# A fused adaLN block: transposes by VectorE blocks and memory, zero-padded matmul operands, and the router later in the tile

**Trace summary.** How to read it: one execution, slowest core, us unless ns; L and a number is a source line. 1 busy time by engine, 2 the same in 40 slices (tenths; PEclk the granted TensorE clock), 3 DMA queues, 4 the chain that set the end, 5 groups by cost and what they waited for, 6 DMA issues and landing times.

```text
span 1338.8 us, 21921 instructions; the slowest of 8 cores (1332.9 to 1338.8 us)
## 1 busy us (share of the span) xinstructions
PE 1284.1 (96%) x7789; PEld 745.4 (56%) x7789; DVE 804.9 (60%) x1854; ACT 305.9 (23%) x465; POOL 51.1 (4%) x98
## 2 busy tenths in 40 slices
PE   7897878899999999999999999999999999999998
PEld 1221534565756566665646575666666565656574
DVE  2536377665666767576656666675757666666421
ACT  1211241511212121312122121213131212122220
POOL 1011001000000000000000000000000000000000
PEclk9988989999999999999999999999999999999999
DMA  8899999647466564646475747646464647573544
GB/s 287 295 238 198 205 189 220 173 132 220 134 184 171 144 174 146 168 138 192 118 236 150 220 134 174 186 140 175 142 187 130 198 118 209 134 220 104 176 133 157
DMA packets 129405, 235.87 MB, mean 176 GB/s; under 512 B 80419, under 2 KB 80823, under 8 KB 124818
## 3 DMA queue, kind: packets, MB, share of 16 engines
q1 hardware_dynamic: 114992, 180.73, 45.4%
q0 software_dynamic: 13248, 53.16, 17.7%
q10 hardware_dynamic: 1058, 0.58, 0.2%
HBM read 211.03 MB, written 25.24 MB: 176 GB/s over the span
## 4 chain that ended last, share of the span: by engine, by line
PE 72%; DMA 14%; DVE 8%; issue 2%; ACT 1%; DVEq 1%; SPq 1%; POOL 0%; ACTq 0%; POOLq 0%
PE ps L696 27%; PE ps L676 26%; PE ps L556 4%; DMA w2r<-W2T 4%; DMA xs<-wmod 3%; PE ps L726 3%; PE ps L650 3%; PE ps L653 3%; DMA w2r<-w2bf_scr 3%; PE ps L621 2%; DMA w2bf_scr<-w2r 2%; DMA h1t<-xnb 1%; DVE h2k L899 1%; DVE tmp L897 1%; DVE st L802 1%
## 5 line engine op out<-in xcount | busy, mean ns | idle before, releaser
L696 PE MATMUL ps<-w2r,hid 128*128 128x512 bf16 x2016 | 450.5, 381 | 18.5 <-DMA w2r<-W2T 16.1
L676 PE MATMUL ps<-h2t,w1t 128*128 128x256 bf16 x4096 | 461.8, 273 | 1.8 <-ACT h2t L1204 1.3
L676 PEld LDWEIGHTS ps<-h2t,w1t 128*128 128x128 bf16 x4096 | 396.6, 98 | 62.5 <-issue 9.8
L696 PEld LDWEIGHTS ps<-w2r,hid 128*128 128x128 bf16 x2016 | 195.8, 98 | 257.8 <-issue 32.6
L1322 ACT ACTIVATE hid<-ps 128x512 bf16<-128x512 f32 x256 | 152.6, 597 | 405.3 <-PE ps L676 405.3
L829 DVE TENSOR_SCALAR h1t<-h1t,sacol 128x256 bf16<-128x256 bf16 x128 | 34.3, 343 | 120.4 <-DMA h1t<-xnb 104.8
L859 DVE TENSOR_TENSOR tmp<-ps,bsb 128x256 f32<-128x256 f32 x32 | 13.6, 425 | 131.8 <-ACT bsb L1298 131.8
L802 DVE BATCH_NORM_STATS2 st<-xs 128x6 f32<-128x512 f32 x128 | 79.1, 681 | 10.8 <-DMA xs<-x 6.6
L1304 ACT ACTIVATE hls<-ps 128x512 f32<-128x512 f32 x32 | 19.1, 598 | 204.6 <-PE ps L653 200.8
L650 PE MATMUL ps<-wgc,h2t 128*128 128x512 bf16 x256 | 61.7, 384 | 3.0 <-ACT h2t L1204 2.0
L653 PE MATMUL ps<-ut,h2t 128*128 128x512 bf16 x256 | 61.0, 381 | 0.0
(11 more groups left out here) (234 smaller groups left out, 961.0 us busy)
## 6 DMA issues: line engine op xcount, KB each, us to landing
w2r<-w2bf_scr SPq DMA_DIRECT2D x240, 512.0 KB, 5.1
xs<-x POOLq DMA_DIRECT2D x32, 512.0 KB, 7.0
out<-xs POOLq DMA_DIRECT2D x30, 512.0 KB, 3.1
w2r<-wmod SPq DMA_DIRECT2D x12, 1024.0 KB, 9.1
xs<-wmod SPq DMA_DIRECT2D x12, 1024.0 KB, 10.4
w1t<-W1T POOLq DMA_DIRECT2D x8, 1024.0 KB, 45.9
w2r<-W2T POOLq DMA_DIRECT2D x16, 512.0 KB, 17.7
w2bf_scr<-w2r SPq DMA_DIRECT2D x16, 512.0 KB, 8.9
```

The costliest lines, as they stand in the source:

```text
L676: mm = pe.matmul(psap[:, 2 + p % 2, T * j:T * (j + 1)], w1t[:, grp, c, o:o + 128], h2t[:, t % 2, c, :], start=(c == 0), stop=(c == 7))
L696: mm = pe.matmul(bout[g][h], hid[:, w % 2, 2 * i + j, 128 * g:128 * (g + 1)], w2r[:, k % 4, j, 512 * h:512 * (h + 1)], start=(w == 0 and i ...
```

**Timings so far.**

| | before |
|---|---|
| median of 3 runs | 1340.62 us (1339.95 to 1343.0) |
| profiled execution | 1339.86 us, span of its slowest core 1338.8 us |
| TensorE busy | 1284.1 us (96%) |
| VectorE busy | 804.9 us (60%) |
| ScalarE busy | 305.9 us (23%) |
| chain that ended last | TensorE 72%, DMA 14%, VectorE 8% |
| waits of TensorE from 250 to 1320 us that the profile names | 5.7 us |
| VectorE idle for the DMA transpose of `xnb` | 104.8 us in 13 times |
| granted TensorE clock | 1.00 from 280 us to the last slice |

**Computes.**

```python
h = _layernorm(x, axis=-1) * (1 + ca) + sa
# attn: spectral filter along the features, 24 bits per token, Golay correction
x1 = jnp.fft.ifft(jnp.fft.fft(h, axis=-1) * filt, axis=-1).real
bits = (jax.nn.sigmoid(x1 @ W_el + b_el) > 0.5).astype(jnp.float32)
x = x + ga * (x1 + _golay_correct(bits) @ W_le + b_le)
h = _layernorm(x, axis=-1) * (1 + cb) + sb
# ffn: two dense products and a router that picks 8 of 512
r = jnp.clip(_layernorm(h, ln_g, ln_b) @ router_W.T + router_b, -10.0, 10.0)
phi, idx = jax.lax.top_k(jax.nn.softplus(r), 8)
Z = phi / (S_sum + EPS) * jnp.tanh(S_sum)          # S_sum: sum of phi
h_lat = jnp.einsum('nd,nkd->nk', h, _unit_rows(raw_U)[idx])
dyn = jnp.einsum('nk,nkd->nd', h_lat * Z, _unit_rows(raw_V)[idx]) * gamma
x = x + gb * (gelu(h @ W1.T) @ W2.T + dyn)
```

**Modification.** Three things. The matmuls with 24, 25 or 12 rows or columns get operands of 128 by 128, padded with zeros. The DMA transposes become four steps: VectorE transposes blocks of 32 x 32, SyncE stores the tile to memory in device DRAM and loads it back with the blocks in their places, and ScalarE (for `h2t`, `zt`) copies into the final layout; `h1t` is kept in block order. The router of tile n moves on TensorE: half 0 from ahead of the third group of the second product to behind it, half 1 into the middle of the last group. VectorE clips both halves ahead of `v_uv`. Some semaphores of the setup are merged, and the DVE statistics of the second norm follow each half.

```diff
-    mwel = A("mwel", [128, 8, 24], BF16)
+    mwel = A("mwel", [128, 8, 128], BF16)
-    h1t = A("h1t", [128, 8, T], BF16)
+    h1t = A("h1t", [128, 8, 8, 32], BF16)
-    wlp = A("wlp", [25, 512], BF16)
-    wlq = A("wlq", [25, 512], BF16)
-    corr = A("corr", [25, T], BF16)
-    syn = A("syn", [12, T], BF16)
+    wlp = A("wlp", [128, 512], BF16)
+    wlq = A("wlq", [128, 512], BF16)
+    corr = A("corr", [128, T], BF16)
+    syn = A("syn", [128, T], BF16)
-    ht_sb = A("ht_sb", [24, 12], BF16)
-    ones12 = A("ones12", [12, 12], BF16)
+    ht_sb = A("ht_sb", [128, 128], BF16)
+    ones12 = A("ones12", [128, 128], BF16)
...
-            mm = pe.matmul(pLAT, mwel[:, k, :], uv[:, k, :], start=(k == 0), stop=(k == 7))
+            mm = pe.matmul(pFULL, mwel[:, k, :], uv[:, k, :], start=(k == 0), stop=(k == 7))
-        pe.matmul(pSYN, ht_sb[:], corr[0:24, :], start=True, stop=True).then_inc(S["syn_mm"], 1)
+        pe.matmul(pFULL, ht_sb[:], corr[:], start=True, stop=True).then_inc(S["syn_mm"], 1)
-        pe.matmul(pWS, ones12[:], syn[:], start=True, stop=True).then_inc(S["ws_mm"], 1)
+        pe.matmul(pFULL, ones12[:], syn[:], start=True, stop=True).then_inc(S["ws_mm"], 1)
...
             for p in range(12, 16 if nxt else 14):
                 pe_w1(pe, t, p)
-            if nxt:
-                pe_route(pe, n, 0)
             pe_w2(pe, t, 2)
...
             if nxt:
+                pe_route(pe, n, 0)
+                pe_w2(pe, t, 3, (0, 2))
                 pe_route(pe, n, 1)
-                pe_w2(pe, t, 3)
+                pe_w2(pe, t, 3, (2, 4))
                 pe_dyn(pe, t)
...
+    def blocks_in(scr, g, width, b4):
+        run = width // 4
+        return AP(scr, g * 128 * width + b4 * run, [[width, 32], [32 * width, 4], [1, run]])
+
+    def h1_store(sp, t):
+        for g in range(2):
             sp.wait_ge(S["xn_c"], 2 * t + g + 1)
-            sp.dma_start_transpose(out=h1t[:, :, 128 * g:128 * (g + 1)], in_=xnb[:, g, :]).then_inc(S[f"h1t{g}"], 16)
+            if t > 3:
+                sp.wait_ge(S[f"h1t{g}"], 64 * (t - 3))
+            sp.dma_start(out=xt_h[g], in_=xnb[:, g, :]).then_inc(S[f"xst{g}"], 16)
+
+    def h1_load(sp, t):
+        sp.wait_ge(S["uv_c"], t)
+        for g in range(2):
+            sp.wait_ge(S[f"xst{g}"], 16 * (t - 2))
+            for b4 in range(4):
+                sp.dma_start(out=h1t[32 * b4:32 * (b4 + 1), 4 * g:4 * (g + 1), :, :].rearrange("p a c j -> p a (c j)"),
+                             in_=blocks_in(xt_h, g, E, b4)).then_inc(S[f"h1t{g}"], 16)
...
+    def v_blocks(v, out, nat, n):
+        return v.transpose(out.rearrange("p (b c j) -> p c b j", b=4, c=n), nat.rearrange("p (c b j) -> p c b j", b=4, c=n))
...
+                nat = tmpb[:, E * g:E * (g + 1)]
+                v.tensor_scalar(nat, xs[:, slot(t, g), :], mv[:, 0, g, 0:1], rst[:, 0, g:g + 1],
+                                ALU.subtract, ALU.mult)
...
+                v_blocks(v, xnb[:, g, :], nat, 8).then_inc(S["xn_c"], 1)
...
                 v_clip(v, n, 0)
+                v_clip(v, n, 1)
                 if m < NT:
                     v_uv(v, m)
-                v_clip(v, n, 1)
                 v_top(v, n)
...
+    def a_h2t(act, n, g):
+        if g == 0:
+            act.wait_ge(S["out_mm"], 2 * n - 2)
+        act.wait_ge(S[f"h2t{g}"], 64 * (n - 1))
+        act.activation(h2t[:, n % 2, :, 128 * g:128 * (g + 1)].rearrange("p c (a j) -> p a c j", a=4),
+                       h2k[:, g, :].rearrange("p (a c j) -> p a c j", a=4, c=8), AF.Copy).then_inc(S["h2t_c"], 1)
```

More of the change, by code:

```diff
@@ L84, in build_nc @@
     w2s_h = nc.dram_tensor("w2bf_scr", [HID, E], BF16, kind="Internal")
+    xt_h = nc.dram_tensor("xt_scr", [2, 128, E], BF16, kind="Internal")
+    ht_h = nc.dram_tensor("ht_scr", [2, 128, E], BF16, kind="Internal")
+    zt_h = nc.dram_tensor("zt_scr", [2, 128, NB], BF16, kind="Internal")
     bcs_h = nc.dram_tensor("bc_scr", [4 * 4 * E], F32, kind="Internal")
@@ L169, in build_nc @@
     nnst = h2k[:, 1, 0:896]
+    tmpb = tmp.ap().bitcast(BF16)
     extb = zt.ap().rearrange("p a b -> p (a b)")[0:32, 0:96]
@@ L209, in sync_program @@
             wmod_load(sp, i)
[L210 to L213, removed]
+        row_store(sp, 0, 2, "gate_ga", 1, "rows_d")
+        row_store(sp, 2, 3, "row_c", 4, "rows_d")
+        row_store(sp, 1, 4, "row_c", 5, "rows_e")
+        row_store(sp, 3, 5, "gate_gb", 1, "rows_e")
         for t in range(NT):
             if t:
-                z_transpose(sp, t)
+                z_store(sp, t)
             for w in range(4):
@@ L223, in sync_program @@
                         w2_load(sp, 16 * t + l)
-                if w == 1 and 0 < t and t + 1 < NT:
-                    h2_transpose(sp, t + 1)
+                if w == 1 and t:
+                    z_load(sp, t)
+                if w == 2 and 0 < t and t + 1 < NT:
+                    h2_store(sp, t + 1, 0)
+                    h2_load(sp, t + 1, 0)
+                    h2_store(sp, t + 1, 1)
+                    h2_load(sp, t + 1, 1)
                 if w == 2 and t == TPB - 2:
@@ L237, in sync_program @@
                 if w == 3 and 0 < t and t + 2 < NT:
-                    h1_transpose(sp, t + 2)
+                    h1_store(sp, t + 2)
+                    h1_load(sp, t + 2)
             if t + 1 < NT:
@@ L280, in z_transpose, with h2_load, z_store @@
+    def h2_load(sp, t, g):
+        sp.wait_ge(S[f"hst{g}"], 16 * (t - 1))
+        for b4 in range(4):
+            sp.dma_start(out=h2k[32 * b4:32 * (b4 + 1), g, :].rearrange("p (a r) -> p a r", a=4),
+                         in_=blocks_in(ht_h, g, E, b4)).then_inc(S[f"h2t{g}"], 16)
+    def z_store(sp, t):
         for g in range(2):
-            if g == 0:
-                sp.wait_ge(S["out_mm"], 2 * t)
             sp.wait_ge(S["z_c"], 2 * t + g + 1)
-            sp.dma_start_transpose(out=zt[:, :, 128 * g:128 * (g + 1)], in_=zk[:, g, :]).then_inc(S[f"zt{g}"], 16)
+            sp.dma_start(out=zt_h[g], in_=zk[:, g, :]).then_inc(S[f"zst{g}"], 16)
@@ L286, in w2_store, with z_load @@
+    def z_load(sp, t):
+        for g in range(2):
+            sp.wait_ge(S[f"zst{g}"], 16 * t)
+            for b4 in range(4):
+                sp.dma_start(out=zk[32 * b4:32 * (b4 + 1), g, :].rearrange("p (a r) -> p a r", a=4),
+                             in_=blocks_in(zt_h, g, NB, b4)).then_inc(S[f"zt{g}"], 16)
     def w2_store(sp, l):
@@ L304, in gpsimd_program @@
         x_load(pool, 0)
-        pool.dma_start(out=ht_sb[:], in_=hth[:]).then_inc(S["ht_d"], 16)
+        pool.wait_ge(S["cst_c"], 1)
+        pool.dma_start(out=ht_sb[0:24, 32:44], in_=hth[:]).then_inc(S["ht_d"], 16)
         pool.dma_start(out=lnbc[:], in_=lnbh[:]).then_inc(S["lnb_d"], 16)
@@ L405, in pe_first @@
         pe.wait_ge(S["gate_gb"], 1)
-        pe.wait_ge(S["bcsb_c"], 2)
+        pe.wait_ge(S["bc_c"], 6)
         pe_bcast(pe, 5, 4)
@@ L470, in pe_setup @@
         pe.wait_ge(S["cst_d"], 112)
-        pe.wait_ge(S["row_sa"], 1)
-        pe.wait_ge(S["row_ca"], 1)
+        pe.wait_ge(S["row_c"], 1)
+        pe.wait_ge(S["row_c"], 2)
         for k in range(16):
@@ L502, in pe_setup @@
         pe_lat(pe, 0)
-        pe.wait_ge(S["row_cb"], 1)
-        pe.wait_ge(S["bcga_c"], 2)
+        pe.wait_ge(S["row_c"], 4)
+        pe.wait_ge(S["bc_c"], 2)
         pe_bcast(pe, 3, 2)
         pe_syn(pe, 0)
-        pe.wait_ge(S["row_sb"], 1)
+        pe.wait_ge(S["row_c"], 5)
         pe_bcast(pe, 4, 4)
@@ L642, in pe_route @@
         else:
-            pe.wait_ge(S[f"h2t{g}"], 16 * (n - 1))
+            pe.wait_ge(S["h2t_c"], 2 * n + g + 1)
             if g == 0:
@@ L659, in pe_w1 @@
         if t == 0 and p < 2:
-            pe.wait_ge(S["bccb_c"], 2)
+            pe.wait_ge(S["bc_c"], 4)
             pe.wait_ge(S["h2t_c"], 2)
@@ L683, in pe_w2 @@
         elif w == 0:
-            pe.wait_ge(S["bcgb_c"], 2)
-            pe.wait_ge(S["row_gb"], 1)
+            pe.wait_ge(S["bc_c"], 8)
+            pe.wait_ge(S["row_c"], 6)
         pe.wait_ge(S["gelu"], 16 * t + 4 * w + 4)
@@ L722, in pe_dyn @@
             else:
-                pe.wait_ge(S[f"zt{g}"], 16 * t)
+                pe.wait_ge(S["zt_c"], t + 1)
             for k in range(4):
@@ L803, in v_moments, with v_norms @@
         v.drain()
+        v_norms(v, k)
+    def v_norms(v, k):
         for g in range(2):
@@ L813, in v_norm1 @@
         for g in range(2):
[L814 to L819, removed]
+            if t < 3:
+                if t:
+                    v.wait_ge(S["h1_mm"], 2 * t)
+                v.tensor_scalar(xnb[:, g, :], xs[:, slot(t, g), :], mv[:, 0, g, 0:1], rst[:, 0, g:g + 1],
+                                ALU.subtract, ALU.mult).then_inc(S["xn_c"], 1)
+            else:
+                nat = tmpb[:, E * g:E * (g + 1)]
+                v.tensor_scalar(nat, xs[:, slot(t, g), :], mv[:, 0, g, 0:1], rst[:, 0, g:g + 1],
+                                ALU.subtract, ALU.mult)
+                if t == 3:
```

(105 more changed lines are left out.)

67 lines of the change are left out of this document (32 added, 35 removed).

**Outcome.** Run time went up by 1.7%.

| | before | after |
|---|---|---|
| median | 1341.31 us | 1364.06 us (8 runs, 1359.19 to 1368.25) |
| ratio after / before | | 1.0171, 95% interval 1.0152 to 1.0191 |
| span of the slowest core in the profiled execution | 1338.8 us | 1361.2 us |
| mean granted TensorE clock of that core | 0.985 | 0.975 |
| waits of TensorE for `uv`, from 250 us on | 0.7 us | 23.5 us |

The change makes the kernel 1.7% slower. A ratio compares the means of the executions outside a slower state of the chip into which any kernel falls now and then, while a median counts all executions, so the two can differ by some tenths of a percent.

What follows compares the result with a forecast made beforehand. The prediction took TensorE's own work to bound the kernel from the second tile on. From 1340.6 us it took 19 for shape changes and 2 for scattered waits, added 2 of waiting: 1321 us, range 1310 to 1337.

Steps and rivals of the forecast that it cites:

- the forecast's term for `uv`: Ahead of the latent product: uv ready at 769 against a start at 769.37 us, no slack, perhaps some tenths of waiting per tile.
- Changes of operand shape cost 0.1 us each, 14 per tile, 19 us in all.: TensorE matmuls: zero-padded operands remove eight changes in the convolution halves and six around latent, syndrome and weight; 19 us saved.
- The second `xnb` would be complete 10.9 us ahead of the latent product.: VectorE: four block transposes ahead move the second normalized tile's completion from 754.25 to about 758.5 us; latent product at 769.37.
- Store and load would take 5 to 6 us: Trip of the normalized tile through memory: 5 to 6 us, against 8.5 us before to the landed transpose.
- The affine step and the butterflies: VectorE work between the landed transpose and uv: 4.6 us.
- The later router leaves time for the other transposes, and 2 or 3 us of scattered waits go.: Router order on TensorE, with an earlier first clip-to-top chain: may remove 2 or 3 us of scattered waits.
- The way to the other side: Two memory trips take 8 to 9 us, uv 2.5 to 3 us late in 13 tiles: 1355 us; slower 0.14.

**Why the prediction was wrong.**

The forecast was 1321 us and faster; measured were 1364.06 us and 1.7% slower. The main cause is that `uv`, which opens each tile on TensorE, comes about 2 us late in nearly every tile: TensorE waits 23.5 us for it on the slowest core, against 0.7 us before, and runs at half clock for about 3 us behind five of these twelve waits. With the transposes of `xnb` alone back on DMA these waits were gone and the kernel took 1330.31 us; with those of `h2k` and `zk` back instead, they were 5.8 us and it took 1321.77 us. There is a second loss: the waits for the W2 ring rose from 2.4 to 9.9 us.

The step that failed is the forecast's term for `uv`: it put the trip of `xnb` through memory (the store, its landing, the loads and theirs, from `xnb` complete to `h1t` there) at 5 to 6 us in every tile, had `uv` ready just in time, and allowed 2 us of waiting in all, where 22.8 us came. The trip took 5.9 to 13.2 us, 7.5 in the median, and the room, from `xnb` complete to TensorE free for the next tile, was 1 us smaller than forecast. In its steps:

- **Changes of operand shape cost 0.1 us each, 14 per tile, 19 us in all.** Right in kind and nearly in size. The padding alone gave 1326.0 us against 1341.35 us, and took a tile without waits from 71.92 to 70.49 us, which is 20 us over 14 tiles; of the difference, 3.2 us are seen as longer waits for the W2 ring on the slowest core. The Trainium skill, on the page "TensorEngine Tiling (Array Packing)", section "Key Properties", says that a change of the tiling mode drains TensorE. The 0.1 us at each change would fit that, as would their end with full operands; that the hold is such a drain is not shown.
- **The second `xnb` would be complete 10.9 us ahead of the latent product.** In the tile read it was 9.9 us ahead (406.66 less 396.74), and 9.8 to 10.3 us in nine of 13 tiles. A block transpose took 1.25 us for 128x1024, near the upper end of the forecast's 0.8 to 1.3 us; the four ahead of this point took 5.0 us, where the sum had 4.25.
- **Store and load would take 5 to 6 us** (the sum used 5.9). In the tile read they took 7.1 us: 2.2 us until the second store had landed, 1.8 us to issue the four loads behind it, one after another on SyncE, 3.2 us for the last one to land, less a little overlap. The affine step and the butterflies took the 4.6 us of the forecast. So 9.9 us of room stand against 7.1 + 4.6 = 11.7 us, 1.8 us late, where the forecast had 0.4 us to spare: 1.2 us of the difference are the trip, 1.0 us the room. Two more runs show both parts. With VectorE's block transposes of `h2k` and `zk` kept but their trips replaced by DMA transposes, the trip of `xnb` was 5.9 to 6.0 us in eight of 13 tiles, inside the forecast, and `uv` was still 0.5 to 0.8 us late in them. Without those block transposes as well the room was 12.1 to 12.5 us, and nine of 13 tiles did not wait. The Trainium skill, on the page "DMA: Bandwidth & Descriptors", section "Anatomy of one DMA — SWDGE (gpsimd) path", puts a fixed part of about 2.0 us on each DMA, mostly the receipt from the target memory. That section is on GpSimd's path; on SyncE's the shortest of the stores and loads of `xnb` took 1.8 us to land and the median 2.4 us, which is near it.
- **The later router leaves time for the other transposes, and 2 or 3 us of scattered waits go.** Wrong in sum. The waits for the syndrome bits (2.1 us) went, but those for the W2 ring rose from 2.4 to 9.9 us. The trip of `h2k` stands in SyncE's order: store, wait, load, twice, some 9 us in which no W2 load can be issued. The four W2 loads then go out as one batch of 2 MB, in some tiles too late for their own group and always ahead of the store of `xnb`. Leaving out VectorE's block transposes of `h2k` and `zk` with the trips kept gained nothing (ratio 1.0192, against 1.0171 for the whole change), since the store then came closer behind the batch and the trip of `xnb` grew to 11.1 us in the median; taking the trips out with the block transposes kept left no ring wait and a ratio of 0.9984.
- **Not in the sum: the clock.** Behind a wait of 2.03 us the granted clock was 0.50 until about 413 us, and 32 matmuls took 5.03 us in place of 3.5. This came behind five of the twelve waits for `uv` on the slowest core and cost 1.7 us each time. Over the execution, 2.5% of 1361.2 us were withheld against 1.5% of 1338.8 us, that is 34 less 20, 14 us.
- **The way to the other side** (trips of 8 to 9 us, `uv` 2.5 to 3 us late in 13 tiles, 1355 us, with 0.14 for slower) had the right mechanism. It overstated the delay of a tile, which was 0.4 to 3.3 us and 2.0 in the mean of twelve, and lacked the half clock and the ring.

The terms close on the slowest cores: 22.8 us more for `uv`, 7.5 us more for the ring, 14 us of clock, less 14 x 1.43 = 20 us of padding and 2.6 us of other waits that went, make 21.7 us; the spans differ by 22.4 us.

**What to carry to other kernels.**

Where a step is to fit into the room ahead of a consumer, write the room and every leg of the chain beside each other, the issue time of each DMA among them; a round trip through memory is a store, a wait, the issues and a landing, and the same one took 5.9 to 13.2 us here, longer where a batch of other loads stood right ahead of it. A wait that an in-order issuing engine makes in the middle of its stream delays all that stands behind it, and the loads that it holds back come as a batch in front of the next urgent one. Part a change that has several pieces: here the padding alone gave 1.2%, the padding with the new order, `xnb` by blocks and memory and the other transposes by DMA 1.5%, and two more transposes by the same method turned that into a loss of 1.7%.

**What the hardware showed that was not expected.**

- A matmul of 25 rows among matmuls of 128 costs 0.1 us going in and 0.1 us coming out (0.32 us in place of 0.21); filled up with zero rows it takes what any matmul of 128 rows and 512 columns takes there.
- A halt of TensorE of 2.0 us, in a kernel that otherwise keeps it busy, was followed by about 3 us at the 1.2 GHz level. Another of 3.84 us (waiting for W2) was too: 16 matmuls of 512 columns took 6.3 us (843.85 to 850.19) in place of 3.5. But behind one of 3.30 us at 336 us the next 32 matmuls ran at full speed (336.88 to 340.38, 3.5 us), so the length of the halt alone does not decide. Of the twelve halts for `uv` on that core five were followed by the lower level (2.03, 2.25, 2.86, 2.46 and 2.75 us), and seven were not, among them those of 3.30 and 2.76 us.
- Issuing one of the loads by SyncE takes 0.30 to 0.46 us, and a 32x32-block transpose on VectorE 1.25 us for 128x1024 in bf16 (0.71 us for 128x512), nearly twice what the same engine needs for a 128x1024 bf16 subtraction (0.69 us).
